# Context keys of two attention stages made in larger pieces, and an experts stage that begins with its ungated expert

**Trace summary.** The page is one execution under the profiler, slowest core; times in us unless marked ns, Lnnn a source line. Parts: engine busy times, 40 slices in busy tenths (PEclk is TensorE's granted clock), DMA queues, the critical chain, the costliest instruction groups (busy, mean ns, idle before and its releaser), DMA issues.

```text
span 4552.8 us, 58082 instructions
## 1 busy us (share of the span) xinstructions
PE 3881.5 (85%) x20460; PEld 2687.3 (59%) x20460; DVE 3184.9 (70%) x7345; ACT 2168.6 (48%) x5229; POOL 1375.4 (30%) x891
## 2 busy tenths in 40 slices
PE   5878777779999969997999998788897779778997
PEld 2323232326776769996888885455564558435776
DVE  5989899995656656666888975566576554444668
ACT  5666667665444512222333348377576522432333
POOL 3989898990000000001222223552320000000004
PEclk8989899889999979998999998699998889977998
DMA  3444444441000010000000010000000010000000
GB/s 111 138 135 148 135 148 130 139 153 39 1 1 1 1 40 29 20 10 13 1 1 1 1 39 1 13 1 1 12 2 2 1 38 1 38 1 19 1 1 19
DMA packets 83429, 180.22 MB, mean 40 GB/s; under 512 B 9051, under 2 KB 14275, under 8 KB 80579
## 3 DMA queue, kind: packets, MB, share of 16 engines
q1 hardware_dynamic: 83139, 176.50, 11.5%
HBM read 173.84 MB, written 2.62 MB: 39 GB/s over the span
## 4 chain that ended last, share of the span: by engine, by line
PE 34%; DVE 12%; ACT 4%; issue 2%; POOL 1%; DMA 0%; DVEq 0%; ACTq 0%; POOLq 0%
PE PS L210 28%; PE PS L217 5%; DVE qg L2059 1%; ACT p L2586 1%; DVE p L3369 1%; DVE stat L287 1%; PE PS L3090 1%; DVE qg L2054 1%; DVE XNr L324 1%; DVE hl L2290 1%; DVE p L3534 0%; DVE W L2295 0%; DVE wc L3294 0%; DVE sm L1570 0%; ACT p L3382 0%
## 5 line engine op out<-in xcount | busy, mean ns | idle before, releaser
L210 PE MATMUL PS<-db,cst 128*128 128x512 f32 x1024 | 543.7, 679 | 155.7 <-DVE db L1205 155.6
L1200 DVE TENSOR_TENSOR_SCAN db<-PS,db 128x512 f32<-128x512 f32 x512 | 591.2, 1204 | 45.0 <-ACT PS L1165 33.0
L210 PEld LDWEIGHTS PS<-db,cst 128*128 128x128 f32 x1024 | 207.4, 213 | 464.5 <-DVE db L1205 237.6
L1875 POOL TENSOR_TENSOR rb<-rb,tb 128x512 f32<-128x512 f32 x32 | 41.1, 1284 | 1342.9 <-DVE tb L1870 1342.7
L217 PE MATMUL PS<-cst,p 128*128 128x128 f32 (+1 forms) x2880 | 398.2, 285 | 54.4 <-DVE pt L3054 22.7
L217 PEld LDWEIGHTS PS<-cst,p 128*128 128x128 f32 (+1 forms) x2880 | 338.2, 150 | 106.8 <-issue 37.1
L210 PE MATMUL PS<-xnT,W 128*128 128x256 f32 (+1 forms) x1056 | 328.7, 458 | 18.0 <-ACT pt L2612 8.0
L1146 POOL TENSOR_TENSOR db<-W,b 128x1024 f32<-128x1024 f32 x128 | 310.3, 2451 | 2.9 <-PE PS L210 2.9
L1146 POOL TENSOR_TENSOR db<-du,b 128x1024 f32<-128x1024 f32 x128 | 307.7, 2430 | 10.1 <-PE PS L210 9.5
L2008 ACT ACTIVATE p<-PS,sm 128x256 f32<-128x256 f32 x256 | 119.0, 470 | 376.7 <-DVE sm L2065 376.7
L210 PEld LDWEIGHTS PS<-xnT,W 128*128 128x128 f32 x1056 | 210.6, 204 | 134.6 <-issue 89.3
(11 more groups left out here) (437 smaller groups left out, 8626.7 us busy)
## 6 DMA issues: line engine op xcount, KB each, us to landing
b<-bc_rows SPq DMA_DIRECT2D x256, 256.0 KB, 3.6
c<-bc_rows SPq DMA_DIRECT2D x256, 256.0 KB, 3.7
W<-in_we SPq DMA_DIRECT2D x9, 1024.0 KB, 4.7
W<-in_w SPq DMA_DIRECT2D x1, 4224.0 KB, 13.0
W<-in_w SPq DMA_DIRECT2D x1, 4122.5 KB, 14.1
W<-in_w SPq DMA_DIRECT2D x1, 4100.0 KB, 12.5
W<-in_w SPq DMA_DIRECT2D x1, 2313.0 KB, 9.9
X<-in_x SPq DMA_DIRECT2D x4, 512.0 KB, 16.6
```

Source lines behind the costliest of these rows:

```text
L210: ins = T.matmul(out, l, r, start=first and i == 0, stop=last and i == len(pairs) - 1)
L1200: V.tensor_tensor_scan(db[:, f, r], self.ring.PS[:, self.BANKS[x % 3], r], db[:, f, r], 0.0, ALU.mult, ALU.add).then_inc(self.sc.sem, 1)
```

**Starting point.**

| What | Value |
|---|---|
| profiled execution | 4554.63 us, span 4552.8 us, mean granted clock 0.915 |
| TensorE busy over the span | 3881.5 us (85%) |
| VectorE, ScalarE, GpSimd busy | 3184.9, 2168.6, 1375.4 us |
| sixteen-head stage, 1075 to 1600 us: slice 1500 to 1525 | TensorE 25.00 us, VectorE 16.28, ScalarE 10.68, GpSimd 0, clock 1.00 |
| head of the experts stage: slice 1625 to 1650 | TensorE 6.50 us, VectorE 16.03, clock 0.50 |
| experts stage, slice 1700 to 1725 | TensorE 25.00 us, VectorE 16.60, ScalarE 6.73, clock 1.00 |
| four-head stage, from 3455 to about 3680: slice 3480 to 3500 | TensorE 11.88 of 20 us, VectorE 13.19, ScalarE 14.90, clock 0.74 |
| experts stage, its 36 rounds | from 1666 to 2100 us, 12.1 us each |
| experts, wait for the last norm (XNr) | 5.8 us |
| experts, ranking on VectorE | five groups of 16 operations: 3.6, 3.6, 3.6, 3.5, 3.5 us |

**Reference program.**

```python
x = layer_norm(x, ln_m_g, ln_m_b)          # the context
lat = layer_norm(latents, ln_l_g, ln_l_b)  # the state
q = lat @ Wq
kv = jnp.concatenate([x, lat], axis=1) @ Wkv
k, v = jnp.split(kv, 2, axis=-1)           # 16 heads of 64
attn = jax.nn.softmax(jnp.einsum('bhid,bhjd->bhij', q, k) * scale, axis=-1)
return (attn @ v, heads joined) @ Wout
```

```python
probs = softmax(flat @ router_w + router_b)     # 8 experts
topk_probs, topk_idx = jax.lax.top_k(probs, 2)  # weights: these two, else 0
shared_out = gelu(flat @ sw1 + sb1) @ sw2 + sb2
h1 = gelu(einsum('td,edh->teh', flat, rw1) + rb1)
mixed = einsum('teh,ehd,te->td', h1, rw2, weights)  # and rb2
return shared_out + mixed
```

**Patch.** Sixteen heads: for each pair of heads, the context keys of four batches (308 columns) are made by one product into a tile of their own, twice in the stage; GpSimd copies each batch's 77 columns to its keys. Four heads: the 616 context rows are normed as five tiles of up to 128 rows, made with batches 0 to 4, and GpSimd copies the 77 of each batch; the first unit of a batch now holds all products, squares, sums, roots and scalings of the batch ahead, the second all turns; the buffers are three instead of two. Experts: the ungated expert comes first, its weights are fetched ahead of the stage, the last norm, logits and gates are made in steps between its rounds and those of the next, the router's bias is added by ScalarE, and the bias product of the last expert has columns of its own.

```diff
...
+            self.pkc, self.kca, self.kg = E.counted("pe_qk", 16), E.counted("act_k", 16), E.counted("pool_km", 8 * NB)
+            other, at = E.W0[0] if E.order[n] % 2 else E.W1, offsets(SPEC[2])[1] + 4096
+            self.kc = [other[:, at + 616 * f:at + 616 * f + 616] for f in range(6)] + [E.tile(f"kc{f}", 616)
+                                                                                     for f in (6, 7)]
...
-        order = [self.N0, self.N0 + 1, 0, 1] if f == 0 else [self.N0 + 2, 2, self.N0 + 3, self.N0 + 4]
-        out = [(0, i) for i in range(8)] if u == 0 else []
-        return out + [(b + 1, i) for i in order if b + 1 < NB]
...
+        return [x for x in out if x[1] < 3 or self.has(x[0], x[1] % 3)]
...
+        return 2 * b + min(b, self.CONTEXT) + j
...
+    def pool_batches(self, e):
+        for b in range(NB):
+            last = ((b + 1) * S2 - 1) // P
+            e.wait_ge(*self.qka(self.item(last, 2) + 1))
+            e.wait_ge(*self.pe_s(4 * self.F * (b + 1 - self.nq)))
+            e.eng.tensor_copy(self.k[b % 2][:, :, S:self.NK], self.kx[:, :, b * S2:(b + 1) * S2]).then_inc(
+                self.kg.sem, 1)
+    def pool_pairs(self, e):
+        for u in range(self.NU):
+            b, f = divmod(u, 8)
+            e.wait_ge(*self.kca(8 * (b // 4) + f + 1))
+            e.wait_ge(*self.pe_s(4 * (u - 7)))
+            e.eng.tensor_copy(self.k[0][:, f, S:self.NK], self.kc[f][:, b * S2:(b + 1) * S2]).then_inc(self.kg.sem, 1)
+    def tile(self, b, j):
+        if j < 2:
+            return P, [self.E.xnT[:, k, (2 * b + j) * P:(2 * b + j + 1) * P] for k in range(2)], 0
+        n = min(P, NB * S2 - b * P)
+        return n, [self.cg[:, k, b * P:b * P + n] for k in range(2)], 256
...
-            mm(T, bank[:, 0:S], [(self.Wk[:, k, wf], xb[:, k, :]) for k in range(2)])
-            mm(T, bank[:, S:self.NK], [(self.Wk[:, k, wf], self.cg[:, k, b * S2:(b + 1) * S2])
-                                       for k in range(2)]).then_inc(self.pk.sem, 1)
+            mm(T, bank[:, 0:S], [(self.Wk[:, k, wf], xb[:, k, :]) for k in range(2)]).then_inc(self.pk.sem, 1)
+            if b in self.MADE:
+                h = self.MADE.index(b)
+                bank = self.ring.take(e, ("kc", f, h), self.kca(8 * h + f + 1))
+                mm(T, bank[:, 0:308], [(self.Wk[:, k, wf], self.cg[:, k, h * 308:(h + 1) * 308])
+                                       for k in range(2)]).then_inc(self.pkc.sem, 1)
...
-                rows, l = self.keys(b, j)
-                bank = self.ring.take(e, ("n", b, j), self.nrd(3 * b + j + 1))
+            m, j = divmod(i, 3)
+            v, (rows, l, lo) = self.item(b, j), self.tile(b, j)
+            if m == 1:
+                bank = self.ring.take(e, ("n", b, j), self.nrd(v + 1))
...
-        rows, lo = (P, 0) if j < 2 else (S2, 2)
-        e.wait_ge(*self.nrd(3 * b + j + 1))
-        bank = self.ring.take(e, ("nT", b, j), self.qka(3 * b + j + 1))
-        turn(e.eng, bank, [(c * P, self.nr[(3 * b + j) % 2][0:rows, c * P:(c + 1) * P], rows, P)
-                           for c in range(lo, 4)], self.E.ident).then_inc(self.nT.sem, 1)
+            elif m == 3:
...
+            if b in self.MADE:
+                h = self.MADE.index(b)
+                e.wait_ge(*self.pkc(8 * h + f + 1))
+                C.activation(self.kc[f][:, h * 308:(h + 1) * 308], self.ring.of(("kc", f, h))[:, 0:308],
+                             ACT.Copy).then_inc(self.kca.sem, 1)
...
+            r = self.rs[v % 3][0:rows, 0:(512 - lo) // 64]
+            if m == 1:
                 e.wait_ge(*self.pn_(v + 1))
-                e.wait_ge(*self.ssd(v - 1))
-                C.activation(self.sq[x][0:rows, lo:512], self.ring.of(("n", b, j))[0:rows, lo:512],
+                e.wait_ge(*self.ssd(v - 2))
+                C.activation(self.sq[v % 3][0:rows, lo:512], self.ring.of(("n", b, j))[0:rows, lo:512],
                              ACT.Square).then_inc(self.sqa.sem, 1)
-                r = self.rs[x][0:rows, 0:(512 - lo) // 64]
+            elif m == 2:
                 e.wait_ge(*self.ssd(v + 1))
                 C.activation(r, r, ACT.Sqrt, scale=1.0 / 64).then_inc(self.rsa.sem, 1)
...
+                e.wait_ge(*self.nT(v + 1))
+                e.wait_ge(*self.pent(1))
+                bv, gk = split(self.ring.of(("nT", b, j)), 4), self.W["gk"][:, 0:1]
+                if j < 2:
+                    e.wait_ge(*self.pe_s(4 * self.F * (b + 1 - self.nq)))
+                    C.activation(self.q[b % 2][:, :, j * P:(j + 1) * P], bv[:, 0:2, :], ACT.Copy, scale=self.gq[:, 0:1])
+                    o = self.k[b % 2][:, :, j * P:(j + 1) * P]
+                else:
+                    o = self.kx[:, :, b * P:b * P + rows]
+                C.activation(o, bv[:, 2:4, 0:rows], ACT.Copy, scale=gk).then_inc(self.qka.sem, 1)
...
-            V.tensor_copy(self.k[0][:, f, :], self.ring.of(("k1", 1, u))[:, 0:self.NK]).then_inc(self.kd.sem, 1)
-        elif i in (3, 4, 5):
-            j, rows, lo = i - 3, P if i < 5 else S2, 0 if i < 5 else 256
-            v, x, nh = 3 * b + j, (3 * b + j) % 2, (512 - lo) // 64
+            V.tensor_copy(self.k[0][:, f, 0:S], self.ring.of(("k1", 1, u))[:, 0:S]).then_inc(self.kd.sem, 1)
...
+            if m == 1:
+                e.wait_ge(*self.sqa(v + 1))
+                V.tensor_reduce(r, h8(self.sq[x]), AX.X, ALU.add).then_inc(self.ssd.sem, 1)
+                return
             e.wait_ge(*self.rsa(v + 1))
             V.tensor_scalar(r, r, 1e-8, None, ALU.max).then_inc(e.own, e.up())
...
             e.wait_ge(*self.qa(8 * b + f + 1))
             e.wait_ge(*self.kd(8 * b + f + 1))
+            e.wait_ge(*self.kg(8 * b + f + 1))
         else:
-            e.wait_ge(*self.qka(3 * b + 3))
+            e.wait_ge(*self.qka(self.item(b, 1) + 1))
+            e.wait_ge(*self.kg(b + 1))
...
+        self.inn.late = {3: 0}
...
     def sp(self, e):
-        self.enter(e)
         for i in range(9):
             if i > 1:
                 e.wait_ge(*self.w(2 * i - 2))
-            e.eng.dma_start(self.raw[i % 2], self.E.A["we"][i]).then_inc(self.we[i % 2].sem, 16)
+            e.eng.dma_start(self.raw[i % 2], self.E.A["we"][self.expert(i)]).then_inc(self.we[i % 2].sem, 16)
             if i == 1:
+                self.enter(e)
                 self.E.load_next(e, self.n)
+    def expert(self, x):
+        return (x + 8) % 9
...
-        T, E, W = e.eng, self.E, self.W
-        self.enter(e)
-        for s in range(7):
-            self.inn.pe(e, s, self.inn.late)
-        rw = split(W["rw"], 2)
-        e.wait_ge(*self.w_ready)
-        bank = self.ring.take(e, "logits", self.lgd(1))
-        for t in range(NT):
-            self.inn.wait(e, t // 4)
-            ins = mm(T, bank[:, t * 8:t * 8 + 8], [(E.xnT[:, k, t * P:(t + 1) * P], rw[:, k, :]) for k in range(2)]
-                     + [(E.ones[0:1, :], W["rb"][0:1, :])])
-        ins.then_inc(self.lgs.sem, 1)
-        e.wait_ge(*self.gate(1))
-        for g in range(4):
-            bank = self.ring.take(e, ("gT2", g), self.gTd(g + 1))
-            turn(T, bank, [(j * P, self.wg[:, 4 * g + j, :], P, 9) for j in range(4)], E.ident).then_inc(self.gT.sem, 1)
+        T, E = e.eng, self.E
+        self.enter(e)
         for r in range(37):
             x, c = divmod(r, 4)
...
+                    self.lgs.sem, 1)
+            elif r == 7:
+                e.wait_ge(*self.gate(1))
+                for g in range(4):
+                    bank = self.ring.take(e, ("gT2", g), self.gTd(g + 1))
+                    turn(T, bank, [(j * P, self.wg[:, 4 * g + j, :], P, 9) for j in range(4)], E.ident).then_inc(
+                        self.gT.sem, 1)
+    def pe_logits(self, e):
+        rw = split(self.W["rw"], 2)
+        e.wait_ge(*self.w_ready)
+        for c in range(4):
+            self.inn.wait(e, c)
+            bank = self.ring.take(e, ("lg", c), self.lga(c + 1))
+            mm(e.eng, bank[0:8, :], [(rw[:, k, :], self.E.xnT[:, k, c * 512:(c + 1) * 512]) for k in range(2)]).then_inc(
+                self.lgm.sem, 1)
...
+                    e.wait_ge(*self.w_ready)
+                    for c in range(4):
+                        e.wait_ge(*self.lgm(c + 1))
+                        C.activation(self.wT[0:8, c * 512:(c + 1) * 512], self.ring.of(("lg", c))[0:8, :], ACT.Identity,
+                                     bias=self.W["rb"][0:8, :]).then_inc(self.lga.sem, 1)
+                elif i == 14:
+                    e.wait_ge(*self.lgd(1))
+                    C.activation(self.pr, self.lg, ACT.Exp).then_inc(self.pe_.sem, 1)
                 self.nxt.act(e, i, self.nxt.early)
                 if r < 36:
+                    e.wait_ge(*self.w_ready)
                     e.wait_ge(*self.h(i + 1))
...
-            e.wait_ge(e.own, e.ups)
-            V.tensor_tensor(self.xp[1][:, c], src, self.xp[0][:, c], ALU.subtract).then_inc(self.xd.sem, 1)
+        self.dve_parts(e, 0)
         self.dve_split(e, 0)
```

(179 more changed lines are left out.)

9 lines of the change are left out of this document (5 added, 4 removed).

**Predicted.** The kernel was taken as a row of stages, with TensorE busy without a break in the sixteen-head stage and waiting in the others; savings 15 + 30 + 30 = 75 us, 4552 - 75 = 4477 us, 8 in 10 between 4448 and 4515.

**After the run.** Faster: a run takes 1.6% less time than it did.

The changed kernel takes 4478.19 us (median; three executions lie between 4477.58 and 4478.25) against 4550.57 us in the same session. The ratio is 0.9841, 95% interval 0.9822 to 0.986: 1.6% faster. One more execution, at 4689.5 us, ran with a mean granted clock of 0.818 and is left out of the ratio.

What follows compares the result with a forecast made beforehand.

Steps and rivals of the forecast that it cites:

- Sixteen heads: 15 us forecast: Sixteen-head stage: 64 records of 308 columns replace 256 of 77, 36 - 19 = 17 us less; 15 us taken after extra ScalarE copies.
- the price of a 77-column record: Sixteen-head stage: each 77-column product was taken to occupy TensorE for 32.2/228 = 0.141 us.
- Experts: 30 us forecast: Head of experts stage: 63 us goes behind the ungated expert, 37 comes back, 26 saved; 4 more for the clock, 30 us.
- the low clock before: Experts stage: 4 us added to the 26 us saving for TensorE's low clock before the change.
- what the rounds pay back: Experts rounds: about 17 us of TensorE for eight logit matmuls and transposes, plus 10 us for ranking paced by VectorE.
- Four heads: 30 us forecast: Four-head stage: TensorE's 35.8 us wait for normed keys mostly goes; 30 us taken, as other TensorE work fills some gap.
- The root's table once a batch: Four-head stage: the root's table is loaded once a batch, listed within the 30 us without a size of its own.
- The other side: Both norm stages: bunched norm work and ranking hold banks, ScalarE and VectorE; GpSimd copies delay scores: 4565 us; slower 0.02.

**Why the prediction was right in sum and wrong in its parts.**

The kernel went from 4550.57 to 4478.19 us; 4477 had been forecast. The sum of 75 us agrees with the 76.5 us by which the span shrank, but that is luck: one part was put 6.4 us too high, two were put 6.5 and 7.4 too low, and stretches that were not touched took 6 us more. The main cause is twofold. In the four-head stage TensorE no longer waits for rows that are normed one after another: with serial order and eight small tiles put back, and nothing else, the stage took 237.9 us, against 200.6 after and 238.0 before the change. In the experts stage TensorE reaches its first output products (hidden layer to output) 52.2 us earlier, and the rounds pay 16 us of it back: with the norm, logits and gates put back ahead of the rounds the stage took 489.4 us, against 473.2 after and 509.7 before.

- **Sixteen heads: 15 us forecast, 8.6 measured.** The step that failed was the price of a 77-column record, taken as busy time over count, 32.2/228 = 0.141 us. From start to start it was 0.101 us, and a 308-column record 0.258 us, not 0.29. So 256 x 0.101 - 64 x 0.258 = 9.4 us were to be had, and with the old products put back alone the stage took 559.6 us instead of 551.1. In "Identifying the Most-Contended Engine", the Trainium skill's page Perfetto Trace Analysis says that matmul busy time is no good measure of how close a kernel is to the roofline, because pipelined instructions look smaller in the trace. Here overlapping records made the group look larger, 0.56 us busy for 0.40 us of progress, and the measurement decides. The time ahead of the first unit grew from 30.4 to 35.2 us, since the products of four batches stand there; that is 32 x (0.258 - 0.101) = 5.0 us, which the 9.4 us hold already.
- **Experts: 30 us forecast, 36.5 measured.** The forecast took 63 us of waits and router work off the head, let 10 us come back and added 4 for the low clock before: 57 us, where 52.2 were measured. One wait that was to go stayed: TensorE stood 7.0 us for the last norm, before it 5.8. And the logits, priced at 16.2 + 9.5 = 25.7 us busy, had filled only 23.5 us until the ranking began. The step that failed most was what the rounds pay back, put at 27 us and measured at 16: 17 us for logits and transposes were about 10 (7.2 + 1.3 + 1.7), and the ranking took 2.7 + 3.3 = 6 us instead of 10. VectorE did set the pace for two rounds, busy 12.9 of 13.9 us and 13.1 of 14.5, but with less to catch up. The prediction also gave all the gain to the hiding. With norm, logits and gates put back ahead of the rounds, in their new form, the stage took 489.4 us: the hiding is worth 16.2 us. The other 20.3 us are, by the timelines, 13.6 from the cheaper logits (9.9 instead of 23.5 us until the ranking begins) and 5.6 from splitting a quarter of the input before the first product; no run undoes these singly.
- **Four heads: 30 us forecast, 37.4 measured.** The mechanism was right: TensorE's wait of 35.8 us for the normed rows fell to 2.8. The sum took that wait, less something for TensorE's other work filling the gap, and nothing else; the step that failed is that TensorE's busy time had no term. Its idle time in the stage fell from 50.6 to 28.6 us, so 22.0 and not 30, with a new wait of 9.5 us for GpSimd's copies in it that had no term either. Its busy time fell by 15.4 us, from 187.4 to 172.0. With eight small tiles put back it was 175.2 us in as many records as before (913 against 912), at a granted clock of 0.95 and 0.88, on the scale where 1 is 2.4 GHz and 0.5 is 1.2 GHz; so 12 us go with the clock and 3 with fewer tiles. The forecast also listed order, fewer tiles and fewer table loads without telling what each is worth. Eight tiles alone cost 4.5 us and serial order alone 15.6; together they cost 37.3, because in the later batches either one already avoids a third norm in series.
- **The table.** "The root's table once a batch" came true: loads for the root fell from 14 to 7, at 1283 ns each. What they are worth by themselves is not shown: with the serial order put back alone they were 11, with eight tiles put back alone 7. ScalarE: Activation LUTs, a page of the Trainium skill, advises in "Rules for kernel authors" to do all of one table set before switching. Its section "What ACT_TABLE_LOAD costs" gives the same 1283 ns and some 1380 ns of draining on top; here the load followed the work before it by 0.02 us (3501.35 to 3501.37) and the root started 0.02 us after it, so only the 1283 ns are seen.
- **The other side.** Held banks and delayed scores, which were to bring 4565 us, showed only as TensorE's wait for GpSimd in the four-head stage, 9.5 us, nearly all of it at the second batch. The GpSimd copies of the sixteen-head stage took 0.25 us each, and TensorE did not wait for them.

**What to carry to other kernels.**

Price a matmul that is to be removed by the distance from its start to the next start, not by busy time over count. When short chains over several engines feed a busy engine, run their steps side by side (all squares, all sums, all roots), a unit ahead of use; and when a change has two remedies for one wait, undo them singly and together, since either may hide the other. Put work that needs the gate behind work that doesn't, but first make the moved work cheap and split no more than the first product needs: here that was the larger half, 20.3 of 36.5 us.

**What the runs showed of the hardware.**

- A fp32 product of 77 columns costs more than its share of columns. Records of 256 columns follow each other at 1.73/8 = 0.216 us, and by columns 77 would take 0.065 us; they took 0.101 us, with a weight load of 128 columns for each. TensorE: Matmul & The Clock Gate, a page of the Trainium skill, says in "Back-to-back issue gap" that in a stream of loads and matmuls the spacing is set by both. The 0.101 us against 0.065 fit this, but no run here separates the load from the product.
- The clock turns a removed wait into more than the wait. In the four-head stage TensorE's idle time fell by 22.0 us, yet 37.4 us were gained: about 12 of the rest came with a granted clock of 0.95 instead of 0.88 for as many records. At the head of the experts stage, where TensorE stood idle for 21 us for the ranking, the slices before the change show the clock at 0.50, the lower level; after it no slice of 25 us from 1600 to 2000 us is under 0.81.
